# Cross-attention and a routed FFN: preparation spread over nine turns, expert numbers read four at a time, sixteen columns for row numbers

**Profiler page.** One profiled execution on the slowest core, in us unless ns is written; L12 is line 12 of the kernel. 1 busy time (PEld: TensorE's weight loads), 2 busy tenths in 40 slices (PEclk: granted clock), 3 DMA queues, 4 the chain that ended last, 5 costly groups with the idle time before them and its releaser, 6 DMA issues.

```text
span 357.0 us, 10170 instructions
## 1 busy us (share of the span) xinstructions
PE 318.1 (89%) x2157; PEld 241.2 (68%) x2158; DVE 279.7 (78%) x1104; ACT 259.1 (73%) x705; POOL 213.7 (60%) x270
## 2 busy tenths in 40 slices
PE   0888988999999999999979979999999989989950
PEld 0654555566665666666545779999998978979940
DVE  7899999888888888888565677777657885877774
ACT  1458888798999999998856457777776765767840
POOL 1433323667766666665677137777776674776770
PEclk9999999999999999999995999999999998999995
DMA  7869811222676897611222546556677797677744
GB/s 245 209 174 316 285 31 45 79 91 88 204 204 207 241 315 228 207 50 61 78 77 108 146 137 186 182 183 194 208 223 223 257 283 249 207 234 217 215 130 139
DMA packets 45895, 63.84 MB, mean 179 GB/s; under 512 B 9619, under 2 KB 36382, under 8 KB 45856
## 3 DMA queue, kind: packets, MB, share of 16 engines
q1 hardware_dynamic: 37936, 46.07, 44.8%
q0 software_dynamic: 7632, 17.07, 13.0%
q10 hardware_dynamic: 288, 0.26, 0.2%
HBM read 37.93 MB, written 27.53 MB: 183 GB/s over the span
## 4 chain that ended last, share of the span: by engine, by line
PE 59%; DVE 12%; issue 11%; POOL 7%; DMA 7%; ACT 1%; POOLq 1%; DVEq 0%; SPq 0%; ACTq 0%
PE ps L672 13%; PE ps L534 9%; PE ps L557 7%; PE ps L544 6%; PE ps L666 5%; PE ps L509 4%; POOL slots L1294 4%; DVE qrow L788 4%; DMA results<-probs,dest 3%; PE ps L693 3%; PE ps L566 3%; PE ps L690 3%; PE ps L678 2%; PE ps L691 2%; DMA x<-x_in_dram 2%
## 5 line engine op out<-in xcount | busy, mean ns | idle before, releaser
L1346 POOL DMA_INDIRECT results<-probs,dest x95 | 100.2, 1055 | 49.3 <-issue 25.2
L788 DVE TENSOR_REDUCE qrow<-ps 128x4 fp32r<-128x512 f32 x128 | 86.1, 684 | 9.4 <-PE ps L534 8.6
L1294 POOL DMA_INDIRECT slots<-slotrow,pos x64 | 64.6, 1009 | 40.4 <-issue 23.7
L1142 ACT ACTIVATE probs<-ps 128x512 f32<-128x512 f32 x128 | 75.2, 601 | 7.0 <-PE ps L544 6.3
L672 PE MATMUL ps<-guw,probs 128*128 (+1 forms) x380 | 78.6, 330 | 0.0
L534 PE MATMUL ps<-scoring 128*128 128x512 f32 x128 | 59.7, 466 | 4.7 <-DVE qrow L788 3.6
L672 PEld LDWEIGHTS ps<-guw,probs 128*128 128x128 f32 x380 | 60.1, 192 | 0.2 <-ACT probs L1231 0.2
L544 PE MATMUL ps<-scoring 128*128 128x512 f32 x128 | 51.2, 402 | 0.0
L534 PEld LDWEIGHTS ps<-scoring 128*128 128x128 f32 x128 | 23.9, 187 | 38.5 <-DVE qrow L788 25.8
L1058 DVE TENSOR_TENSOR probs<-probs,ps 128x96 f32<-128x96 f32 x95 | 24.0, 253 | 31.0 <-ACT probs L1215 27.1
L1221 ACT COPY probs<-ps 128x256 f32<-128x256 f32 x95 | 35.3, 372 | 13.4 <-PE ps L693 7.9
(11 more groups left out here) (125 smaller groups left out, 623.1 us busy)
## 6 DMA issues: line engine op xcount, KB each, us to landing
krows<-slots SPq DMA_DIRECT2D x95, 132.0 KB
qrow<-results SPq DMA_DIRECT2D x15, 512.0 KB
guw<-gate_up SPq DMA_DIRECT2D x16, 384.0 KB
slots<-cst SPq DMA_DIRECT2D x4, 1056.0 KB, 10.3
dw<-down SPq DMA_DIRECT2D x8, 384.0 KB
krows<-ctx_k SPq DMA_DIRECT2D x4, 512.0 KB, 4.9
x<-x_in_dram SPq DMA_DIRECT2D x4, 512.0 KB, 5.9
xn<-x_by_group SPq DMA_DIRECT2D x16, 128.0 KB, 2.1
```

The costliest lines, as they stand in the source:

```text
L788: nc.vector.reduce_max(qrow[:, b.slot, q, g, :, 3, 0], max_ps[u % 2].rearrange("p (j t) -> p j t", t=S), AX).then_inc(max_taken, 1)
L1142: nc.scalar.activation(probs[:, h, :], exp_ps[h % 2], ACT.Exp, scale=SCALE).then_inc(exp_taken, 1)
L1294: nc.gpsimd.indirect_dma_start(slots, bass.IndirectOffsetOnAxis(pos[:, b.slot, k:k + 1], 0), slotrow[:, b.slot, :], None).then_inc(scatter ...
L1346: nc.gpsimd.indirect_dma_start(results, bass.IndirectOffsetOnAxis(dest[:, t.slot:t.slot + 1], 0), yout[:, t.slot, :], None, bounds_check=N ...
```

**Old kernel.**

| | value |
|---|---|
| time of the profiled execution | 358.88 us |
| its span | 357.0 us |
| PE busy | 318.1 us (89%) |
| DVE busy | 279.7 us (78%) |
| ACT busy | 259.1 us (73%) |
| POOL busy | 213.7 us (60%) |

**Task.**

```python
def _L0_xattn_ref(q, k, v):                  # KVH, G, D = 8, 4, 8
    scores = jnp.einsum('bkgsd,bktd->bkgst', qh, kh) * scale
    attn = jax.nn.softmax(scores, axis=-1)
    out = jnp.einsum('bkgst,bktd->bkgsd', attn, vh)
...
def _L0_ffn_ref(hidden_states, router_w, gate_w, up_w, down_w):   # E, I, TOP_K = 32, 96, 4
    probs = jax.nn.softmax(x @ router_w.T, axis=-1)
    rw, sel = jax.lax.top_k(probs, TOP_K)
    rw = rw / jnp.sum(rw, axis=-1, keepdims=True)
    # for each expert e:
    w_tok = jnp.sum(jnp.where(sel == e, rw, 0.0), axis=-1)
    h = jax.nn.silu(x @ gw.T) * (x @ uw.T)
    acc = acc + w_tok[:, None] * (h @ dw.T)
...
x = x + _L0_xattn_ref(_layernorm(x), ctx_512, ctx_512)
x = x + _L0_ffn_ref(_layernorm(x))
```

**Change tried.** The two attention programs of DVE and POOL become 19 turns written out, where four turns of a loop ran twice. What they prepare ahead is placed by tables: the statistics of chunk 1, which DVE made before its first turn, are made in turn -1; those of chunk 2 go over turns 0 and 1, those of chunk 3 over turns 2 to 8, and the joining of chunk 3's keys is halved over turns 3 and 4. PE reads the experts' numbers four at a time (at pages 33, 37, 41 and so on, and four old ones again at pages 48, 64 and 80), where it read 16 at page 32 and up to 20 at pages 48, 64 and 80. `dest` has 16 columns for 8, so that DVE's write of a page's row numbers waits for the scatter 16 pages back, not 8; the loops of `dest`'s writer and of POOL's scatters have 16 pages to an iteration for 8. `wsum` takes the memory of `seed1`.

```diff
-NORMS_AT = {0: 2, UNROLL - 1: 3}
+NEWTON = ("sq", "corr", "rstd", "shift")
+NORMS_AT = {(-1, 0): [(1, "stats0")], (-1, 1): [(1, "stats1")], (-1, 2): [(1, "stats2")], (-1, 3): [(1, "stats3")],
+            (-1, 4): [(1, f"aggr{n}") for n in range(4)], (-1, 5): [(1, "ve")], (-1, 7): [(1, n) for n in NEWTON],
+            (0, 2): [(2, "stats0")], (0, 3): [(2, "stats1")], (0, 4): [(2, "stats2")], (0, 5): [(2, "stats3")],
+            (1, 2): [(2, f"aggr{n}") for n in range(4)], (1, 3): [(2, "ve")], (1, 7): [(2, n) for n in NEWTON],
+            (2, 4): [(3, "stats0")], (2, 5): [(3, "stats1")], (5, 3): [(3, "stats2")], (6, 3): [(3, "stats3")],
+            (7, 3): [(3, f"aggr{n}") for n in range(4)], (7, 5): [(3, "ve")], (8, 3): [(3, n) for n in NEWTON]}
+SEEDS_AT = {-1: 1, 1: 2, 7: 3}
+KEYS_AT = {(0, 1): ("high", 1, 0, UNROLL), (0, 6): ("join", 1, 0, UNROLL), (1, 0): ("high", 2, 0, UNROLL), (1, 5): ("join", 2, 0, UNROLL),
+           (2, 2): ("high", 3, 0, UNROLL), (3, 3): ("join", 3, 0, UNROLL // 2), (4, 3): ("join", 3, UNROLL // 2, UNROLL)}
+LOW_AT = {0: 1, 1: 2, 2: 3}
...
+NUMBERS = 4
+DEST = 2 * RING
...
-            def load_experts(t):
-                old = 0 if t.k == FIRST_PAGES else LAG
-                n = min(2 * RING, PAGES - t.k) + old
-                first = t.times(1, -FIRST_PAGES - old)
+            def load_experts(t, n):
+                first = t.times(1, -FIRST_PAGES)
...
             def expert_turn(t):
-                if t.k >= FIRST_PAGES and t.k % (2 * RING) == 0 and live(t, PAGES):
-                    load_experts(t)
+                if t.k > FIRST_PAGES and t.k % (2 * RING) == 0 and live(t, PAGES):
+                    load_experts(t.plus(-LAG), LAG)
+                if t.k > FIRST_PAGES and t.k % NUMBERS == 1 and live(t, PAGES):
+                    load_experts(t.plus(-1), min(NUMBERS, PAGES - t.k + 1))
...
-            for name in norm1_v.names[:-4]:
-                norm1(1, name)
-            attention(dve, turn)
+            for k in range(-3, B + 3):
+                turn(Idx(0, k))
...
             def set_rows(t):
                 dve.wait_ge(dest_v.sem, dest_v.at("hit", t))
-                if not t.first:
-                    dve.wait_ge(y_out[t.slot], t.turns(16))
-                nc.vector.tensor_scalar(dest[:, t.slot:t.slot + 1], ...
+                d = t.k % DEST
+                if not (isinstance(t.p, int) and t.k < DEST):
+                    dve.wait_ge(y_out[t.slot], t.turns(16, -16))
+                nc.vector.tensor_scalar(dest[:, d:d + 1], ...
...
-            steps_of(dve, FIRST_PAGES, SUMS_FROM, expert_turn, RING)
+            steps_of(dve, FIRST_PAGES, SUMS_FROM, expert_turn, DEST, RING)
...
-            attention(pool, turn)
+            for k in range(-3, B + 3):
+                turn(Idx(0, k))
...
-            for k in range(RING):
-                scatter_results(Idx(0, k, RING))
-            steps_of(pool, RING, PAGES, scatter_results, RING)
+            steps_of(pool, 0, PAGES, scatter_results, DEST, RING)
```

More of the change, by code:

```diff
@@ L228, in xattn_moe @@
         warm = sb("warm", [P, 2, 1])
-        wt, wsum = sb("wt", [P, B, TOP_K]), sb("wsum", [P, B])
+        wt, wsum = sb("wt", [P, B, TOP_K]), seed1
         hit = sb("hit", [P, TOP_K])
         dsum = sb("dsum", [P, 2])
-        dest = sb("dest", [P, RING], U32)
+        dest = sb("dest", [P, DEST], U32)
         page = krows[:, :, :, :].rearrange("p b q t -> p (b q t)")[:, 0:RING * ROW].rearrange("p (r c) -> p r c", c=ROW)
@@ L655, in load_experts @@
                 for n, v in enumerate(values):
-                    expert[t.k - old + n] = v
+                    expert[t.k + n] = v
             def tile_of(w, e):
@@ L724, in high_keys, with join_parts @@
                 nc.vector.tensor_copy(khigh[:, :], chunk_keys(c)).then_inc(krows_v.sem, 1)
-            def join_parts(c):
-                done = 0 if c else NQ * S
-                raw = chunk_keys(c)[:, done:]
+            def join_parts(c, first, last):
+                cols = slice(first * NQ * S, last * NQ * S)
+                raw = chunk_keys(c)[:, cols]
                 dve.wait_ge(krows_v.sem, krows_v.at("low", Idx(0, c)))
-                nc.vector.scalar_tensor_tensor(raw.bitcast(F32R), khigh[:, done:].bitcast(F32), cst[:, C_SPLIT:C_SPLIT + 1], raw,
-                                               ALU.mult, ALU.add).then_inc(krows_v.sem, 1)
+                op = nc.vector.scalar_tensor_tensor(raw.bitcast(F32R), khigh[:, cols].bitcast(F32), cst[:, C_SPLIT:C_SPLIT + 1], raw,
+                                                    ALU.mult, ALU.add)
+                if last == UNROLL:
+                    op.then_inc(krows_v.sem, 1)
             def first_diagonal():
@@ L776, in norm1 @@
                     nc.vector.scalar_tensor_tensor(shift1[:, bs], mv1[:, bs, 0], -1.0, rstd1[:, bs], ALU.mult, ALU.mult).then_inc(inc, 1)
[L778 to L783, removed]
             def take_max(b, u):
@@ L906, in turn @@
                     do(take_max, b.plus(1), u)
[L907 to L914, removed]
+                    for c, name in NORMS_AT.get((b.k, u), ()):
+                        norm1(c, name)
+                    if (b.k, u) in KEYS_AT:
+                        part, c, first, last = KEYS_AT[b.k, u]
+                        if part == "high":
+                            high_keys(c)
+                        else:
+                            join_parts(c, first, last)
                     if u == 0:
@@ L948, in _ @@
             first_diagonal()
-            join_parts(0)
+            join_parts(0, 1, UNROLL)
             nc.vector.tensor_copy(reached[:, :], cst[:, C_REACHED:C_REACHED + P]).then_inc(zeroed_v, 1)
@@ L1051, in set_rows @@
                 dve.wait_ge(dest_v.sem, dest_v.at("hit", t))
-                if not t.first:
-                    dve.wait_ge(y_out[t.slot], t.turns(16))
-                nc.vector.tensor_scalar(dest[:, t.slot:t.slot + 1], dsum[:, t.k % 2:t.k % 2 + 1], OUTSIDE, limit[:, t.one()], ALU.add, ALU.max).then_inc(dest_v.sem, 1)
+                d = t.k % DEST
+                if not (isinstance(t.p, int) and t.k < DEST):
+                    dve.wait_ge(y_out[t.slot], t.turns(16, -16))
+                nc.vector.tensor_scalar(dest[:, d:d + 1], dsum[:, t.k % 2:t.k % 2 + 1], OUTSIDE, limit[:, t.one()], ALU.add, ALU.max).then_inc(dest_v.sem, 1)
             def hidden(t):
@@ L1308, in turn @@
                 do(low_part, b.plus(2))
-                if b.k == -2:
-                    seed_norm1(1)
                 if not (isinstance(b.p, int) and b.k > B):
                     do(scatter_rows, b.plus(-4), 2, 3)
-                if 0 <= b.k < B // UNROLL - 1:
-                    low_keys(b.k + 1)
+                if b.k in LOW_AT:
+                    low_keys(LOW_AT[b.k])
                 if isinstance(b.p, int) and b.k == 3:
@@ L1322, in turn @@
                     do(add, b.plus(-1))
-                if b.k in NORMS_AT:
-                    seed_norm1(NORMS_AT[b.k])
+                if b.k in SEEDS_AT:
+                    seed_norm1(SEEDS_AT[b.k])
                 do(scatter_rows, b.plus(-3), 1)
@@ L1345, in scatter_results @@
                 alone(pool)
-                nc.gpsimd.indirect_dma_start(results, bass.IndirectOffsetOnAxis(dest[:, t.slot:t.slot + 1], 0), yout[:, t.slot, :], None,
+                d = t.k % DEST
+                nc.gpsimd.indirect_dma_start(results, bass.IndirectOffsetOnAxis(dest[:, d:d + 1], 0), yout[:, t.slot, :], None,
                                              bounds_check=NROWS - 1, oob_is_err=False).then_inc(y_out[t.slot], 16)
-            for k in range(RING):
-                scatter_results(Idx(0, k, RING))
-            steps_of(pool, RING, PAGES, scatter_results, RING)
+            steps_of(pool, 0, PAGES, scatter_results, DEST, RING)
 def constants():
```

**Forecast.** DVE's statistics bound the start, PE 34 to 66 us with DVE carrying preparation, and PE alone from 88 us. Attention's 2 us and the experts' 6.5 sum to 8.5, so 357.4 becomes 348.9 us, between 345.0 and 353.0.

**Effect.** Run time went down by 2.6%.

The changed kernel takes 349.19 us (median of four runs, 348.31 to 349.94), against 357.52 us for the kernel before (median of four, 356.51 to 357.97): a ratio of 0.974, with a 95% interval of 0.969 to 0.979. The profiled execution took 349.11 us, its span 347.0 us, ten less than the span of before, whose profiled execution was 1.4 us slower than its median.

The account below looks back on a forecast made before the run.

Parts of the forecast that it names:

- 2 us for the attention: Attention stage: earlier first maximum and thinned turns 2 to 4 give 2 us, all carried to the end.
- 6.5 us for the experts: Expert stage: short reads, clock and POOL's waits give about 6.5 us, after leaving 1.5 us for the loop's own cost.
- The first maximum would begin 1.1 us earlier: Attention start: moving chunk 1's statistics starts the first maximum about 1.1 us earlier; they return in turn -1, with few gaps.
- Thinning turns 2 to 4: Attention, 34 to 66 us: less DVE preparation in these turns should recover part of PE's 2.6 us of gaps.
- code that would have to be fetched anew: DVE's and POOL's written-out programs stall once or twice each turn; with unhidden PE reads, about 360 us; slower has 0.05.
- PE's long reads of numbers stall it at pages 48, 64 and 80: Expert stage: PE stands 0.69, 1.63 and 1.39 us there, reading up to 20 numbers in 1.3 to 2.0 us.
- Reads of four should be hidden behind the matmuls queued ahead: Expert stage, PE: a read of four, 0.30 us on SP, should be hidden behind queued matmuls.
- The gap at page 64 halves the clock, 1.6 us more: Expert stage: PE's gap at page 64 halves its clock for two pages, some 1.6 us more.
- POOL has a gap of 1.58 us at the end of each loop of eight and falls behind: Expert stage: POOL's 1.58 us gap every 8 pages puts it behind and makes DVE wait for its results.
- 1 us was counted: Expert stage: twice the row-number columns and half the loop ends take away about 1 us of DVE's waits for POOL.
- gaps of 3.7 us: Expert stage: PE's gaps of 0.69, 1.63 and 1.39 us before one transpose at pages 48, 64 and 80.
- 1.5 left over: Expert stage: 1.5 us left for the loop's own cost at pages 64 and 80.

**Why the prediction was right in the sum and wrong in its terms.**

The forecast of 348.9 us stands beside 349.19 measured. But it counted 2 us for the attention and 6.5 us for the experts, and the traces show 5.3 and 4.6, of which 1.6 us are a fall of the clock in the one trace of before. Without it the experts give 3.0 us, and 5.3 and 3.0 make the 8.3 us between the medians. Two errors of opposite sign, 3.3 us too little and 3.5 us too much, cancelled; that the sum came out is luck.

The main cause of the faster time is in the attention: DVE, which supplies the maxima that PE waits for, was given less to do in the turns where it was full, and fewer operations of its sequencer stand between its own. With the attention part of the change alone the kernel took 351.63 us against 357.94 (ratio 0.986, 5.1 us), and its first expert page came 5.6 us earlier than before. A turn is PE's work from one sequence's sums of values to the next; turn 3 is the one that makes the exponentials of sequence 3. Nearly half is the place of chunk 3's preparation (its first norm and keys): with it alone put back where it stood, the changed kernel took 351.49 us instead of 349.19, its first expert page came 2.4 us later, and turns 3 and 4 went back from 9.4 and 9.6 us to 11.4 and 11.0. Another 2.2 us is the writing-out: with nothing moved and the turns only written out the kernel took 355.26 us against 357.94 (ratio 0.994), and with DVE's alone 355.19 us against 356.73 (ratio 0.995). Some 0.5 us is left for the moves of chunks 1 and 2, which no run made alone; three kernels with the same attention program differ by 0.9 us at their first expert page, so this rest is no more than a sign.

Point by point:

- *The first maximum would begin 1.1 us earlier, and the statistics return one turn later.* Right as a mechanism: from PE's first scores to the first maximum it was 1.56 us and is now 0.58. As the scores themselves came 0.48 us later in that execution, the gain on the clock was 0.5 us. Little of it lasts: from the first scores to the first sums of values it was 12.6 us and is 12.4. The turn that begins there, turn 1, then took 8.62 us for 9.57; ahead of it and in it chunk 2's statistics no longer stand all in one turn.
- *Thinning turns 2 to 4 would recover part of PE's 2.6 us of gaps.* This is the term that was most too small. Turns 3 and 4 alone became 3.8 us shorter, 0.5 us of it by the writing-out. The 2.6 us was the stretch less PE's busy time, taken as the most that could be won. It isn't: where PE waits for DVE after each product, its products stand alone and read longer, 0.50 us, where back to back they read 0.39 or 0.40 and overlap. From 34 to 66 us PE did 195 instructions before and 218 after, 12% more, while its busy time rose by 6%. The Trainium skill, "Perfetto Trace Analysis", section "Identifying the Most-Contended Engine", has it that matmul busy time is a poor measure of what is left, as pipelined matmuls look smaller, and that the busy share of the weight loads is one of the better ones. The trace agrees: the weight loads rose by 10%, from 17.70 to 19.47 us.
- *No term for the writing-out.* The prediction named it only as a risk, as code that would have to be fetched anew. It was a gain of 2.2 us, in the turns from the fourth on. In the loop the chain of waits has register operations of DVE's sequencer of 40 ns, with 40 to 90 ns of issue about them, between its small operations, and from one such operation to the next maximum it took 0.97 us where it takes 0.47 written out. Nearly all of the gain came when only DVE's turns were written out. That the register operations, and not another cost of the loop, make all of it is read from the chain and was not tried. No stall for fetched code is seen: most turns take 9.40 to 9.43 us.
- *PE's long reads of numbers stall it at pages 48, 64 and 80.* Right: the page steps there fell from 2.49, 3.44 and 3.21 us to 1.75 (now at page 49), 1.89 and 1.67, reads of four take 0.34 us in the median where 16 to 20 took 1.3 to 2.0, and with these reads alone the kernel was 2.0 us faster (354.96 us against 357.94, ratio 0.994).
- *Reads of four should be hidden behind the matmuls queued ahead.* Right up to page 48, where every step behind one stays at 1.34 us, and only in part from there on: in the changed kernel the steps behind them at pages 49 to 73 are 1.42 to 1.75 us, 1.6 us more than the usual in sum. At pages 53 and 57 the reads were long themselves, 0.71 and 0.56 us. At page 49 the chain goes through DVE's register operations as its loop of sums begins, so that not all of the 1.6 us is the reads'. Page 68, with 1.84 us, waited for its load of 5.2 us.
- *The gap at page 64 halves the clock, 1.6 us more.* The clock did fall there in the trace of before, to 0.58 of full speed from 296 to 298 us, after a gap of 1.63 us, and two steps took 2.13 and 2.19 us. But it stayed at 1.00 behind gaps of 1.57 us at the same page with DVE's turns written out and of 1.55 us with the sixteen columns. The execution with the fall was also 1.4 us over its kernel's median. So the fall is no set price of such a gap, and it shouldn't have been in the sum. How often the kernel before has it can't be told, as one trace of it was kept.
- *POOL has a gap of 1.58 us at the end of each loop of eight and falls behind.* Wrong. That gap came once, ahead of page 44's scatter, and was PE's stall at page 48 passed on: the scatter began 1.03 us after the copy of its page had ended, just as the two before it, and with the short reads alone the gap is 0.87 us. POOL fell behind at one other place, page 49, whose scatter began 2.36 us after its copy, and made it up by page 55. The loops of sixteen have the same 2.36 us there, and the changed kernel too, so that fewer loop ends took nothing of it away. Apart from that and the last two pages, each scatter began 1.0 to 1.5 us after the copy of its page. What did cost was the landing of scatters, 4.4 and 4.9 us at the two places looked at, on which DVE waited for a free column and PE behind it. The sixteen columns with their longer loops, alone, gave 1.6 us (355.68 us against 357.94, ratio 0.995, interval 0.7 to 2.6 us), where 1 us was counted, and removed those waits.
- *The sum for the experts.* The terms written down don't make 6.5 us: gaps of 3.7 us, the clock's 1.6 and the waits' 1.0, less 1.5 left over, are 4.8, and 6.2 if the three page steps beyond 1.34 us (5.1 us) are taken for the gaps.

By the ratios the three parts give 5.1, 2.0 and 1.6 us, 8.7 in sum, against 9.3 by the ratio of the whole and 8.3 by its medians. By the medians they give 6.3, 3.0 and 2.3 us, 11.6 in sum. So no large gain is left unnamed, but the smaller parts are known only to a microsecond or so. How the gain of the sixteen columns divides between the columns and the longer loops wasn't tried, nor what makes POOL late at page 49.

**What to carry to other kernels.**

To size what an engine can gain when it waits on another at every step, compare the time of a stage's repeated unit (a turn, a page) in the crowded stretch with that in a free one, and don't take the gaps between busy rows as the bound: here the gaps said 2.6 us, and two turns of 11.4 us against 9.5 us said 3.8, which is what they gave. Look in the chain of waits for the sequencer's register operations of a loop when many small operations stand between the ones that others wait for. Before an engine's gap is taken for its own, compare the start of its operation with the end of what it works on. And before a slow clock enters a sum, look whether it comes in more than one trace.

**What the runs showed of the hardware.**

A read of numbers from memory into PE's registers costs nearly in proportion to their count: of 19 reads of four in the changed kernel 14 took 0.33 to 0.36 us and the others 0.50 to 0.98, and 16 to 20 took 1.3 to 2.0 us. The short ones up to page 48 were hidden behind PE's queued products, and so was the one of before at page 32, where the step stayed at 1.34 us after a 1.49 us one. The long ones at pages 48, 64 and 80 weren't, nor in full the short ones from page 49 on.

A loop of DVE with small operations lost 0.1 to 0.5 us a turn of 9.4 us against the same turns written out. The Trainium skill, "Advanced Engine Details and Errata", section "Sequencer Loop", has the sequencer push an engine's instructions into a queue and execute control instructions itself; the trace agrees, with DVE's sequencer rows of 20 to 40 ns standing in the chain between its small operations.

The clock of PE, at its higher level (1.00) until then, averaged 0.58 over 2 us behind a gap of 1.63 us in one execution, so it was mostly at its lower level; in others it stayed at 1.00 behind gaps of 1.43 to 1.57 us. These two answers are for the stretch from 296 to 298 us, first before:

```profile
296.00:298.00 2.00, 2.00 (x11) 1.88 (x10) 0.74 (x4) 1.12 (x4) 0.43 (x1) 0.58 0.89 330
```

and then with the turns written out:

```profile
296.00:298.00 2.00, 2.00 (x17) 1.93 (x15) 1.85 (x10) 1.58 (x6) 1.49 (x2) 1.00 0.66 235
```

PE is busy for all of the 2 us in both, with 11 instructions in the one and 17 in the other.
